# A kernel of a scan and a feed-forward block: four of eleven down tiles decoded by planes, the norm taken by halves of the tokens, gates one tile earlier, low parts on GpSimd

## What was changed

Four down tiles instead of five are decoded in the scan by planes, and seven instead of six by the tree. The last output, x1, its statistics and the norm go through the 256 tokens in two halves, and TensorE turns each half as it comes. The low part of the tokens is now taken by VectorE from the bank (before: a matmul with a negative identity and a copy by ScalarE). Where two steps are decoded behind one state, ScalarE copies the first one's units a state earlier. Gates stand one tree tile earlier. The low parts of the tree's weights and of h (all but the last) move from VectorE to GpSimd. ScalarE's lines are split around other work, the last four down tiles are multiplied half by half, and the output is combined and stored in smaller pieces.

```diff
-    JD = 5
+    JD = 4
...
-        GATES = ((), (0,), (1, 2), (3, 4), (5, 6), (7, 8), (9,), (10,))
-        assert TREE == 6 and [j for g in GATES for j in g] == list(range(JT))
+        GATES = ((0,), (1, 2), (3, 4), (5,), (6, 7), (8,), (9,), (10,))
+        assert len(GATES) == TREE + 1 and [j for g in GATES for j in g] == list(range(JT))
+
+        def early(n):
+            return max(0, SCAN_STEPS[n + 1] - SCAN_STEPS[n] - 1)
...
-            for tt in range(TT):
-                sp.wait_ge(S["out_ready"], tt + 1)
-                sp.dma_start(out[tt * P:(tt + 1) * P, :], out_sb[:, tt, :]).then_inc(S["out_stored"], 16)
-            sp.wait_ge(S["out_stored"], TT * 16)
+            sp.wait_ge(S["out_ready"], 2)
+            sp.dma_start(out[0:P, :], out_sb[:, 0, :]).then_inc(S["out_stored"], 16)
+            for c in range(2):
+                cols = slice(c * (HID // 2), (c + 1) * (HID // 2))
+                sp.wait_ge(S["out_ready"], 3 + c)
+                sp.dma_start(out[P:TO, cols], out_sb[:, 1, cols]).then_inc(S["out_stored"], 16)
+            sp.wait_ge(S["out_stored"], 3 * 16)
...
-            pool.wait_ge(S["fin_stat"], 4)
-            pool.tensor_tensor(nsc[:, 2, :], nsc[:, 0, :], half[:, 0:TT], ALU.pow).then_inc(S["npow"], 1)
-            pool.wait_ge(S["npow"], 1)
-            pool.tensor_scalar(nsc[:, 3, :], nsc[:, 2, :], 256.0, 1.0, ALU.mult, ALU.mult).then_inc(S["npow"], 1)
+            for tt in range(TT):
+                pool.wait_ge(S["fin_stat"], 6 * tt + 6)
+                pool.tensor_tensor(nsc[:, 2, tt:tt + 1], nsc[:, 0, tt:tt + 1], half[:, tt:tt + 1], ALU.pow)\
+                    .then_inc(S["npow"], 1)
+
+            def low_down(j):
+                pool.wait_ge(S["wdhi_ready"], j + 1)
+                pool.tensor_tensor(wd_lo[:, JD + j, :], pair[:, j % 2, 0, :], wd_hi[:, JD + j, :], ALU.subtract)\
+                    .then_inc(S["wdlo_ready"], 1)
+
+            def low_h(j):
+                r = rows(j)
+                pool.wait_ge(S["hhi_ready"], j + 1)
+                pool.tensor_tensor(h_lo[0:r, j, :], q_gate[0:r, j % RING, :], h_hi[0:r, j, :], ALU.subtract)\
+                    .then_inc(S["hlo_ready"], 1)
+
+            for j in range(TREE):
+                low_down(j)
+                for i in GATES[j]:
+                    low_h(i)
...
-                    for s in range(SCAN_STEPS[n - 1], SCAN_STEPS[n]):
+                    for s in range(SCAN_STEPS[n - 1] + early(n - 1), SCAN_STEPS[n]):
...
+                    for s in range(SCAN_STEPS[n], SCAN_STEPS[n] + early(n)):
+                        copy_units(s)
+                        if s + 2 < NS:
+                            cast(s + 2)
...
-            lines(0)
-            lines(1)
+            act.wait_ge(S["bit0_ready"], 1)
+            act.wait_ge(S["ht_ready"], (DS - 2) * TT)
+            for k in ACT_LINES:
+                line(0, k)
+            act.wait_ge(S["bit0_ready"], 2)
+            act.wait_ge(S["ht_ready"], DS * TT)
+            for k in ACT_LINES[:3]:
+                line(1, k)
             for g in range(KG // 2):
                 act.wait_ge(S["xnt_ready"], g + 1)
                 act.copy(xt_hi[:, 2 * g:2 * g + 2, :], bank[3 + g][:].rearrange("p (a t) -> p a t", t=TO))\
                     .then_inc(S["xhi_ready"], 1)
-            for g in range(KG // 2):
-                act.wait_ge(S["xsub_ready"], g + 1)
-                act.copy(xt_lo[:, 2 * g:2 * g + 2, :], bank[3 + g][:].rearrange("p (a t) -> p a t", t=TO))\
-                    .then_inc(S["xlo_ready"], 1)
+            for k in ACT_LINES[3:]:
+                line(1, k)
             for j in range(TREE):
...
                     gate(i)
                 high_down(j)
-                if j:
-                    for i in GATES[j - 1]:
-                        high_h(i)
                 if j + 2 < TREE:
-                    lines(j + 2)
-            for j in range(TREE, TREE + 2):
+                    act.wait_ge(S["bit0_ready"], j + 3)
+                    for k in ACT_LINES[:2]:
+                        line(j + 2, k)
                 for i in GATES[j]:
-                    gate(i)
-                for i in GATES[j - 1]:
                     high_h(i)
-            high_h(JT - 1)
+                if j + 2 < TREE:
+                    for k in ACT_LINES[2:]:
+                        line(j + 2, k)
+            for i in GATES[TREE]:
+                gate(i)
+                high_h(i)
...
+                if i == 0 and j + 2 < TREE:
+                    lowest_bit(j + 2)
+                    line_seven(j + 2)
+                if i and j + 1 < TREE:
+                    mask(j + 1, i - 1)
+                if i == 2 and j + 1 < TREE:
+                    mask(j + 1, 2)
 
...
 
-            def low_h(j):
+            def last_low_h(j):
                 r = rows(j)
                 dve.wait_ge(S["hhi_ready"], j + 1)
                 dve.tensor_tensor(h_lo[0:r, j, :], q_gate[0:r, j % RING, :], h_hi[0:r, j, :], ALU.subtract)\
-                    .then_inc(S["hlo_ready"], 1)
+                    .then_inc(S["last_low"], 1)
 
             lowest_bit(0)
             line_seven(0)
-            last_output(DS - 1)
...
+            for i in range(3):
+                mask(0, i)
+
+            dve.wait_ge(S["merged"], 2)
...
+                step = 6 * tt
+                dve.wait_ge(S["ht_ready"], (DS - 1) * TT + tt + 1)
+                dve.scalar_tensor_tensor(acc_d[:, tt, :], bank[TURN_BANK[tt]][:], ct[:, tt, DS - 1:DS],
+                                         acc_d[:, tt, :], ALU.mult, ALU.add).then_inc(S["accd_done"], 1)
+                dve.wait_ge(S["accd_done"], tt + 1)
+                dve.tensor_tensor(x1[:, tt], acc_d[:, tt], gz[:, tt], ALU.mult).then_inc(S["fin_stat"], 1)
+                dve.wait_ge(S["fin_stat"], step + 1)
+                dve.tensor_tensor(x1[:, tt], x1[:, tt], out_sb[:, tt], ALU.add).then_inc(S["fin_stat"], 1)
+                dve.wait_ge(S["fin_stat"], step + 2)
+                dve.bn_stats(stats2[:, tt, :], x1[:, tt, :]).then_inc(S["fin_stat"], 1)
+                dve.wait_ge(S["fin_stat"], step + 3)
+                dve.bn_aggr(mv2[:, tt, :], stats2[:, tt, :]).then_inc(S["fin_stat"], 1)
+                dve.wait_ge(S["fin_stat"], step + 4)
+                dve.tensor_scalar(nsc[:, 0, tt:tt + 1], mv2[:, tt, 1:2], EPS, 2.0 ** -16, ALU.add, ALU.mult)\
+                    .then_inc(S["fin_stat"], 1)
+                dve.tensor_scalar(nsc[:, 1, tt:tt + 1], mv2[:, tt, 0:1], -1.0, None, ALU.mult)\
+                    .then_inc(S["fin_stat"], 1)
...
             dve.wait_ge(S["unit_ready"], unit_no(NS))
             for tt in range(TT):
+                dve.wait_ge(S["npow"], tt + 1)
                 dve.tensor_scalar(xn[:, tt], x1[:, tt].rearrange("p (g w) -> p g w", w=HALF).unsqueeze(2)
-                                  .broadcast_to([P, KG, 2, HALF]), nsc[:, 1, tt:tt + 1], nsc[:, 3, tt:tt + 1],
+                                  .broadcast_to([P, KG, 2, HALF]), nsc[:, 1, tt:tt + 1], nsc[:, 2, tt:tt + 1],
                                   ALU.add, ALU.mult).then_inc(S["xn_ready"], 1)
-            select(0)
-            mask(1, 2)
-            low_down(0)
-            for j in range(1, TREE):
-                select(j)
+            select(0, 0)
+            for g in range(KG // 2):
+                dve.wait_ge(S["xhi_ready"], g + 1)
+                dve.tensor_tensor(xt_lo[:, 2 * g:2 * g + 2, :], bank[3 + g][:].rearrange("p (a t) -> p a t", t=TO),
+                                  xt_hi[:, 2 * g:2 * g + 2, :], ALU.subtract).then_inc(S["xlo_ready"], 1)
+            line_seven(1)
+            for j in range(TREE):
+                for i in range(1 if j == 0 else 0, 3):
+                    select(j, i)
                 for i in GATES[j]:
                     gate(i)
...
+            for i in GATES[TREE]:
+                gate(i)
+                last_low_h(i)
+
+            for c in range(2 * TT):
+                tt, cols = c // 2, slice((c % 2) * (HID // 2), (c % 2 + 1) * (HID // 2))
                 dve.wait_ge(S["dn_ready"], tt + 1)
-                dve.scalar_tensor_tensor(out_sb[:, tt, :], bank[OUT_BANK[tt]][:], out_scale, x1[:, tt, :],
+                dve.scalar_tensor_tensor(out_sb[:, tt, cols], bank[OUT_BANK[tt]][:, cols], out_scale, x1[:, tt, cols],
                                          ALU.mult, ALU.add).then_inc(S["out_ready"], 1)
...
+            for tt in range(TT):
+                pe.wait_ge(S["xn_ready"], tt + 1)
+                for g in range(KG // 2):
+                    for a in range(2):
+                        m = pe.matmul(bank[3 + g][:, (a * TT + tt) * P:(a * TT + tt + 1) * P],
+                                      xn[:, tt, 2 * g + a].rearrange("p two w -> p (two w)"), ident, is_transpose=True,
+                                      start=(tt == 0 and a == 0), stop=(tt == TT - 1 and a == 1))
+                    if tt == TT - 1:
+                        m.then_inc(S["xnt_ready"], 1)
 
...
```

(104 more changed lines are left out.)

## The computation

```python
def ssm(hidden, z):                  # hidden: context (b, 512, 256); z: layernorm(x), turned
    u = silu(causal_conv4(in_proj_w @ hidden) + conv_b)                  # (b, 512, 512)
    dt_lo, Bm, Cm = split(x_proj_w @ u, (16, 16, 16))
    delta = softplus(dt_proj_w @ dt_lo + dt_proj_b)
    A = -exp(A_log)                                                       # (512, 16)
    state = state * exp(delta_t * A) + (delta_t * u_t) * B_t              # for each token t
    y_t = sum over n of state[:, n] * C_t[n]
    return (y + D * u) * silu(z)

x = x + ssm(ctx_1024, layernorm(x))
t = layernorm(x)
h = silu(t @ lut[gate_idx].T) * (t @ lut[up_idx].T)                       # 1376 wide
out = x + h @ lut[down_idx].T
```

## The kernel as it stood

| | before |
|---|---|
| median of 3 runs | 270.25 us (270.09 to 270.55) |
| the profiled execution, slowest core | 271.11 us, span 269.1 us |
| spans of the 8 cores | 264.7 to 269.1 us |
| TensorE busy | 218.4 us (81%) |
| VectorE (DVE) busy | 235.5 us (88%) |
| ScalarE (ACT) busy | 189.1 us (70%) |
| GpSimd (POOL) busy | 96.4 us (36%) |

### One profiled run, no edit

The page is one execution under the profiler, slowest core; times in us unless marked ns, Lnnn a source line. Parts: engine busy times, 40 slices in busy tenths (PEclk is TensorE's granted clock), DMA queues, the critical chain, the costliest instruction groups (busy, mean ns, idle before and its releaser), DMA issues.

```text
span 269.1 us, 3290 instructions; the slowest of 8 cores (264.7 to 269.1 us)
## 1 busy us (share of the span) xinstructions
PE 218.4 (81%) x1081; PEld 114.7 (43%) x1081; DVE 235.5 (88%) x446; ACT 189.1 (70%) x305; POOL 96.4 (36%) x53
## 2 busy tenths in 40 slices
PE   5996996399788888888898869976607999599994
PEld 2441342245333333333343344432306887378771
DVE  0698799999999999999999999988789899988432
ACT  1239899629969586958696789698798999750310
POOL 0201720663567375738573767553310000000000
PEclk9998769669999999999999997999757999899999
DMA  6783483207428937865688299852000000000002
GB/s 126 166 218 85 119 214 107 76 0 166 151 76 214 248 93 225 213 201 141 151 215 215 55 255 216 150 109 78 0 0 0 5 0 2 0 0 2 0 0 78
DMA packets 12976, 29.39 MB, mean 109 GB/s; under 512 B 4352, under 2 KB 4480, under 8 KB 12960
## 3 DMA queue, kind: packets, MB, share of 16 engines
q1 hardware_dynamic: 8016, 21.40, 26.6%
q0 software_dynamic: 2016, 7.60, 15.4%
q10 hardware_dynamic: 2928, 0.19, 0.9%
HBM read 22.60 MB, written 0.56 MB: 86 GB/s over the span
## 4 chain that ended last, share of the span: by engine, by line
DVE 52%; PE 18%; ACT 13%; issue 8%; DMA 6%; SPq 1%; DVEq 0%; POOL 0%; POOLq 0%
DVE plane L592 21%; DVE h L679 15%; PE bank L946 7%; PE bank L961 5%; DVE pair L739 5%; DMA idx_in<-in_idx_gu 4%; ACT idx_s L380 4%; PE bank L837 4%; ACT bank L389 3%; DMA win_sb<-in_win_t 3%; ACT w_gu L368 2%; PE bank L864 1%; ACT wd L372 1%; PE bank L924 1%; DVE delta L646 1%
## 5 line engine op out<-in xcount | busy, mean ns | idle before, releaser
L837 PE MATMUL bank<-plane,table 128*128 128x512 f16 (+1 forms) x432 | 112.0, 399 | 14.9 <-ACT w_gu L368 10.2
L310 POOL TENSOR_TENSOR h<-du,b_rows 128x2048 f32<-128x2048 f32 x15 | 67.8, 4520 | 59.1 <-DVE plane L592 46.3
L592 DVE TENSOR_SCALAR plane<-idx_s 128x1024 f16<-128x1024 int16 (+1 forms) x216 | 74.8, 421 | 4.2 <-ACT idx_s L380 4.2
L837 PEld LDWEIGHTS bank<-plane,table 128*128 128x128 f16 x432 | 42.1, 102 | 78.5 <-DVE plane L592 22.5
L679 DVE TENSOR_TENSOR_SCAN h<-bank,h 128x512 f32<-128x512 f32 x64 | 72.9, 1202 | 0.0
L389 ACT ACTIVATE bank<-delta,neg_a 128x512 f32<-128x512 f32 x64 | 41.7, 688 | 28.4 <-DVE h L679 28.4
L946 PE MATMUL bank<-xt_hi,w_gu 128*128 128x256 f16 (+1 forms) x176 | 39.1, 273 | 0.2 <-ACT xt_lo L527 0.2
L946 PE MATMUL bank<-xt_lo,w_gu 128*128 128x256 f16 (+1 forms) x176 | 39.0, 273 | 0.0
L907 PE MATMUL bank<-consts,h 128*128 128x128 f32 x128 | 22.2, 298 | 13.3 <-DVE h L679 13.0
L380 ACT ACTIVATE idx_s<-idx_in,consts 128x1024 int16<-128x1024 int32 (+1 forms) x27 | 30.8, 1142 | 1.7 <-DMA idx_in<-in_idx_gu 1.6
L496 ACT ACTIVATE pair<-bit,lut_s,lut_d 128x512 f32<-128x512 int16 x42 | 30.2, 806 | 0.0
(11 more groups left out here) (113 smaller groups left out, 201.3 us busy)
## 6 DMA issues: line engine op xcount, KB each, us to landing
idx_in<-in_idx_gu SPq DMA_DIRECT2D x20, 512.0 KB, 4.7
b_rows<-b_scratch SPq DMA_DIRECT2D x8, 512.0 KB, 5.7
acc_d<-y_part POOLq DMA_DIRECT2D x7, 512.0 KB, 8.3
z_t<-y_part POOLq DMA_DIRECT2D x6, 512.0 KB, 7.3
idx_in<-in_idx_dn SPq DMA_DIRECT2D x10, 256.0 KB, 6.2
xg_sb<-in_x_gate SPq DMA_DIRECT2D x1, 1024.0 KB, 8.6
idx_d<-in_idx_dn POOLq DMA_DIRECT2D x1, 768.0 KB, 7.9
idx_in<-in_idx_gu SPq DMA_DIRECT2D x2, 384.0 KB, 5.7
```

Of the source, the lines that this page charges most:

```text
L310: pool.tensor_tensor(h[:, n % HSLOTS], du[:], b_rows[:, g % 2, n % GRP:n % GRP + 1, :].to_broadcast([P, ET, L]), ALU.mult).then_inc(S["db_ ...
L592: dve.tensor_scalar(plane[:, s % 2, q, 0:w], idx_s[:, s % 2, 0:w], float(q), None, ALU.is_equal).then_inc(S["planes_ready"], 1)
L837: m = pe.matmul(bank[DEC_BANK[k % 3]][:, 0:w], table[:, q, :], plane[:, s % 2, q, c:c + w], start=(q == 0), stop=(q == PLANES - 1))
```

## On the chip

Change in run time: -2.9%.

The changed kernel took 262.25 us (median of 4 runs, 261.93 to 264.05), the kernel before 270.18 us beside it. The ratio is 0.9707, with a 95% interval of 0.967 to 0.9745: faster by 2.9%.

The account below looks back on a forecast made before the run. VectorE was taken to set the scan's pace, and TensorE's matmuls with about 6 us of holds the feed-forward. Gains of 3.4 + 1 + 3.5, about 8 us, gave 262.5 us, range 259.5 to 266.5 us.

Parts of the forecast that it names:

- The scan: one step less, 3.4 us: In the scan, paced by VectorE: one of 27 decoding steps goes, eight planes at 422 ns each, ending it about 3.4 us earlier.
- The earlier copies, counted as nothing: At the scan's last turn: earlier copies of decoded units stop holding up TensorE, but masks fill most of that gap; counted nothing.
- The norm by halves, 1 us: Between last output and matmuls: halves hide GpSimd's power and part of the transposes, taken as 1 us.
- The feed-forward, 6 us of holds less 2 to 3 us for the seventh tree tile: In the feed-forward: about 6 us of TensorE holds mostly go, the late seventh tree tile costs 2 to 3; about 3.5 left.
- VectorE relieved by 0.686 us a tree tile: In the feed-forward: 0.686 us of low part per tree tile leaves VectorE, helping TensorE run almost without holds until the down tiles.
- The slower end: At the feed-forward's end: ScalarE and GpSimd can't keep up, seventh tree tile ends 10 us behind the matmuls, 273 us; slower 0.04.

## Afterwards

### Why the prediction was right in its time and wrong in its parts

The prediction was 262.5 us against a measured 262.25 us. None of the terms behind it measured as sized: the scan gave 4.5 us and not 3.4, the way from the last output to the first gate matmul 2.4 and not 1, the feed-forward 0.7 and not 3.5. That the errors cancelled was luck.

**The main cause.** The gain of 8 us does not come from the moved down tile that gives the change its name. With that tile moved back and all else of the change kept, the kernel took 261.88 us, 3.1% less than before (ratio 0.9693, 0.964 to 0.9745) and as good as the whole change (262.25 us, ratio 0.9707). What the tile gave the scan (139.0 to 136.3 us) it took from the feed-forward (53.8 to 56.8 us). Alone in the kernel before, the tile shortened the scan by 2.75 us and left the feed-forward as it was. What remains of the gain are three things. ScalarE's earlier copies give 1.7 us of scan and 0.2 us behind it: without them the kernel took 264.11 us. Norm by halves and what was moved around it give 2.4 us of stages, from the last output to the first gate matmul (14.9 to 12.5 us); this is read from the two traces and was not run alone. And the removal of TensorE's hold, its wait in the middle of the feed-forward, gives 3.7 us (57.5 to 53.8 us with six tree tiles): with the gates and the low parts of tree and h both back in their old places in that kernel, the stage took 60.4 us and the kernel 267.45 us. So the two parts are worth 6.6 us there; 2.9 of these only pay for a further hold that the rest of the change would have brought (60.4 against 57.5 us). The three make 8.0 us.

**The scan: one step less, 3.4 us.** Mis-sized, and one gain beside it was missed. The term took a decoding step out of the scan and priced it at eight planes times their mean of 0.422 us, but the planes of a step overlap and take 2.77 us together; the moved tile shortened the scan by 2.75 us alone in the kernel before and by 2.7 us in the changed one. The measured 4.5 us are this and 1.7 us from the earlier copies.

**The earlier copies, counted as nothing.** This step failed. The prediction looked only at the gap before TensorE turns the last state, which masks fill. The copies also stood in front of the casts of the next indices, and VectorE waited 0.89 and 0.79 us for those casts in the two steps before the last scan. Without the earlier copies both waits are there, with them neither.

**The norm by halves, 1 us.** The mechanism was right, the size too small: 1.8 us to the norm and 0.6 us from there to the first matmul. VectorE's wait for GpSimd's power before the norm went from 1.1 to 0.4 us. The prediction did not count that the masks and the second tile's lowest bit left this chain for the place in front of the last output, where VectorE had idled 1.3 us for TensorE anyway.

**The feed-forward, 6 us of holds less 2 to 3 us for the seventh tree tile.** The mechanism came true: behind its first gate matmul TensorE waited only once, 2.3 us before the last down tiles. The net of 3.5 us failed: it measured 0.7 us. The holds were mis-sized. The prediction took 51 us for the matmuls, from a row that holds 27 of 30 matmuls; the undisturbed stage takes 52.9 us, so the holds and the slow clock behind them came to 4.6 us. With six tree tiles the change removes 3.7 of these; most of the other 0.9 us is a low clock at the start of the stage, which the prediction did not count (1.0 to 1.6 us on six of eight cores of that kernel; the last section shows it). The seventh tile costs 3.0 us, at the upper end of the forecast. Seven tree tiles make 53.45 us of selections on VectorE, and the last of them sets the end: TensorE stands still for 2.3 us before the last down tiles, and on the slowest core the granted clock in the last stretch (254 to 260 us) is 0.72. In the kernel before the same tile cost the feed-forward nothing (57.45 against 57.50 us) and TensorE did not wait for it: the hold in the middle had put TensorE so far behind that the last tree was done in time.

**VectorE relieved by 0.686 us a tree tile.** Not measurable as a gain. With the low parts of tree and h back on VectorE the changed kernel took 262.58 us (262.14 to 263.26), 0.3 us more than the change (261.93 to 264.05), less than the spread of the runs. VectorE takes 8.7 us for them, but GpSimd's low parts had slowed its other work, the large predicated copies from 2.47 to 2.78 us and the lowest bit from 0.285 to 0.606 us. What GpSimd does give is order: the low part of h comes in the tile of its gate, not a tile later. So with the gates in their old places the low parts on GpSimd keep the hold away by themselves (52.9 us for the stage), and so do earlier gates with the low parts on VectorE, which leave a wait only at the end (run with seven tree tiles alone); with neither, TensorE waited 5.7 us in two holds. The two parts do the same job, and against the hold one would have done.

**The slower end** that was named, ScalarE and GpSimd falling behind VectorE so that the seventh tree ends 10 us after the matmuls, did not come. The tree ended late by 2.3 us of TensorE's waiting, and VectorE's selections set it: GpSimd was done 2.5 us after the last of them (250.56 to 253.06 us).

### What to carry to other kernels

A change with several parts can be right in its sum while its main part gives nothing: move each part back alone, and set the stages side by side core by core, before building further on it. Work that is moved from one stage to a later one is free only as long as another wait hides it; remove that wait, and the moved work becomes the end. And price a run of short instructions from the time of the whole run in the timeline, not from count times mean.

### What the runs showed of the hardware that was not expected

**GpSimd and VectorE's predicated copies take turns.** GpSimd's rows of the changed kernel in order of time: the same low part of 128x256 takes 2.30 us while VectorE runs a predicated copy, and 0.67 us after VectorE's last one.

```profile
231.54 2.30 POOL L361 TENSOR_TENSOR h_lo<-q_gate,h_hi 128x256 f16<-128x256 f32 x1 [0.56 <-ACT h_hi L537]
...
252.39 0.67 POOL L361 TENSOR_TENSOR h_lo<-q_gate,h_hi 128x256 f16<-128x256 f32 x1
```

VectorE pays as well. A copy that starts while GpSimd works takes longer, and one that starts with GpSimd idle does not:

```profile
223.11 2.48 DVE L751 COPY_PREDICATED pair<-bits,pair 128x2048 f32<-128x2048 int16 x1
...
230.17 3.17 DVE L751 COPY_PREDICATED pair<-bits,pair 128x2048 f32<-128x2048 int16 x1
```

At 230.17 GpSimd was in a low part of the tree (229.82 to 230.98); at 223.11 its last one of the tree had just ended, and the low part of h started at 223.69 had to wait (3.08 us for two, against 0.67 us for one). The Trainium skill says in "Trainium Architecture — The Big Picture", section "What this means for kernel authors", that the port pair shared by VectorE and GpSimd is "an exclusive lock (not a bandwidth split)". These durations agree with it: each operation is late by about the rest of the other. Not every operation of VectorE does this. In the scan, where VectorE was busy all the time with planes and scans, GpSimd's tensor_tensor of 128x2048 took 4.52 us, no more for an element than the 1.16 us of its 128x512 in the tree.

**TensorE's clock after a wait.** In these stretches of the changed kernel (core 3; PEclk is the third number from the right), TensorE had nothing to do from 188 to 194 us. The turned tokens and the first matmuls then ran at a granted clock of 0.50, that is 1.2 of 2.4 GHz, and the first gate and up tile took 5.22 us where an undisturbed one takes 3.49, as in the chain of the kernel before.

```profile
188.00:194.00 6.00, 0.00 (x0) 0.00 (x0) 5.73 (x11) 5.88 (x9) 0.57 (x1) 0.66 0.00 0
194.00:200.00 6.00, 3.65 (x16) 3.28 (x16) 5.45 (x10) 2.25 (x5) 1.04 (x1) 0.50 0.00 0
200.00:203.00 3.00, 2.67 (x13) 1.90 (x14) 3.00 (x6) 2.60 (x4) 0.00 (x0) 0.50 0.00 0
...
254.00:260.00 6.00, 5.07 (x15) 1.78 (x15) 1.75 (x4) 0.00 (x0) 0.00 (x0) 0.72 0.12 44
```

The wait of 2.3 us at 250.8 was likewise followed by slower matmuls, 5.96 us (253.11 to 259.07) on this core; on core 4 the same matmuls after the same wait took 4.27 us. So such a wait costs its own length and, on three of the eight cores, up to 1.7 us more.

The start of the feed-forward differs between cores in the same way. These are its first 4 us in the changed kernel with six tree tiles, on core 5 and on core 1:

```profile
199.30:203.30 4.00, 4.00 (x20) 2.74 (x21) 4.00 (x8) 2.23 (x4) 0.00 (x0) 0.50 0.01 2
...
199.90:203.90 4.00, 4.00 (x34) 2.97 (x35) 4.00 (x7) 2.22 (x4) 0.00 (x0) 1.00 0.02 6
```

Six of that kernel's cores were granted 0.50 to 0.64 there and took 53.7 to 54.3 us for the stage; the two at 1.00 took 52.7 us. In the six kernels with the norm by halves 28 of 48 cores were under 0.7 in these 4 us, in the two with the old norm none of 16 was under 0.89. So the earlier first matmul was in part paid for with a slower clock. With the norm by halves TensorE also waits 1.3 us or more between the turned tokens and the first gate matmul, where it waited 0.2 us at most; that this wait lowers the clock was not run alone. Whether keeping TensorE busy through the norm would pay was not tried.
